# Wide keys written by ScalarE from PSUM instead of by GpSimd, in a four-layer decoder kernel

**Trace summary.** One profiled execution on the slowest core, in us unless ns is written; L12 is line 12 of the kernel. 1 busy time (PEld: TensorE's weight loads), 2 busy tenths in 40 slices (PEclk: granted clock), 3 DMA queues, 4 the chain that ended last, 5 costly groups with the idle time before them and its releaser, 6 DMA issues.

```text
span 1631.6 us, 30882 instructions
## 1 busy us (share of the span) xinstructions
PE 1273.6 (78%) x12244; PEld 921.0 (56%) x12244; DVE 992.6 (61%) x3020; ACT 833.2 (51%) x1555; POOL 347.8 (21%) x674
## 2 busy tenths in 40 slices
PE   2788885687777789887786999776797888867778
PEld 1455553355554577655554777544575675545568
DVE  7856564455567556565576655656665646676642
ACT  0355654235337863343659544337656543477572
POOL 4133332312112221120212211112122112112110
PEclk9999996598798789997787999887797999977988
DMA  8140001006500000232300003330200050220000
GB/s 284 53 183 1 2 1 61 1 1 139 115 7 1 1 3 3 67 73 60 65 2 1 3 3 67 67 65 20 46 1 4 1 122 13 66 65 2 1 4 4
DMA packets 75578, 68.50 MB, mean 42 GB/s; under 512 B 3485, under 2 KB 71205, under 8 KB 74921
## 3 DMA queue, kind: packets, MB, share of 16 engines
q1 hardware_dynamic: 74426, 64.07, 15.7%
q10 hardware_dynamic: 1008, 2.46, 0.4%
HBM read 40.27 MB, written 26.21 MB: 41 GB/s over the span
## 4 chain that ended last, share of the span: by engine, by line
PE 46%; ACT 15%; DVE 13%; issue 3%; DMA 2%; POOL 1%; SPq 0%; DVEq 0%; POOLq 0%
PE own L691 6%; PE own L699 6%; PE own L562 4%; DVE nmax L917 4%; PE core L543 4%; PE core L510 4%; ACT sx L1294 3%; PE own L683 3%; PE core L489 2%; PE core L523 2%; ACT L1486 1%; PE own L446 1%; DVE pT L931 1%; ACT sx L1364 1%; ACT sx L1365 1%
## 5 line engine op out<-in xcount | busy, mean ns | idle before, releaser
L1294 ACT ACTIVATE sx<-core 128x1024 f32<-128x1024 f32 x160 | 157.1, 1023 | 167.6 <-PE core L543 124.4
L1028 DVE SCALAR_TENSOR_TENSOR x<-own,gate,x 128x128 f32<-128x128 f32 x384 | 130.9, 347 | 141.8 <-PE own L699 108.0
L1523 POOL TENSOR_SCALAR rs<-mv 128x1 f32<-128x1 f32 x192 | 46.2, 241 | 656.5 <-DVE mv L882 656.3
L699 PE MATMUL own<-later,pT 128*128 128x128 f32 x1024 | 150.7, 296 | 28.0 <-ACT pT L1329 27.4
L917 DVE TENSOR_REDUCE nmax<-core 128x16 f32<-128x2048 f32 x64 | 146.4, 2287 | 39.5 <-PE core L510 39.0
L699 PEld LDWEIGHTS own<-later,pT 128*128 128x128 f32 x1024 | 134.5, 205 | 46.9 <-ACT pT L1329 41.0
L562 PE MATMUL own<-sx,v 128*32 128x128 f32 x3072 | 130.7, 302 | 38.6 <-ACT sx L1294 36.2
L691 PE MATMUL own<-xnT,later 128*128 128x128 f32 x1024 | 150.0, 295 | 7.2 <-DVE x L1028 6.7
L691 PEld LDWEIGHTS own<-xnT,later 128*128 128x128 f32 x1024 | 133.2, 204 | 26.2 <-DVE x L1028 14.8
L1532 POOL TENSOR_TENSOR kX<-qk,first 128x512 f32<-128x512 f32 x80 | 84.4, 1056 | 233.2 <-ACT qk L1257 122.4
L510 PE MATMUL core<-kX,qk 32*128 32x256 f32 x1280 | 103.4, 441 | 37.7 <-issue 15.7
(11 more groups left out here) (292 smaller groups left out, 2587.1 us busy)
## 6 DMA issues: line engine op xcount, KB each, us to landing
sx<-shift SPq DMA_DIRECT2D x64, 256.0 KB, 4.8
shift<-sx SPq DMA_DIRECT2D x32, 384.0 KB, 4.9
shift<-pT SPq DMA_DIRECT2D x32, 384.0 KB, 5.0
later<-in_butterfly SPq DMA_DIRECT2D x18, 512.0 KB, 6.7
later<-in_later SPq DMA_DIRECT2D x1, 7207.5 KB
pT<-in_later ACTq DMA_DIRECT2D x2, 1024.0 KB, 5.3
first<-in_first SPq DMA_DIRECT2D x1, 1066.5 KB
out<-x_all SPq DMA_DIRECT2D x16, 64.0 KB, 1.5
```

The source lines that it names most:

```text
L699: last = nc.tensor.matmul(own[u][:, 0:128], plane(hidden[u], c), field("L3_ffn_W2")[:, a:a + 128], start=(c == 0), stop=(c == 3))
L1028: return nc.vector.scalar_tensor_tensor(out=x[u][:, :], in0=y, scalar=gate[u][:, e:e + 1], in1=x[u][:, :], op0=ALU.mult, op1=ALU.add)
L1294: nc.scalar.activation(halves_of(sx[u])[:, half], halves_of(core)[:, half], ACT.Exp, scale=HSCALE)\
```

**Timings so far.**

- time, median of 3: 1633.69 us
- profiled execution: 1633.41 us, span 1631.6 us, granted TensorE clock 0.87
- PE (TensorE matmul): 1273.6 us busy, 78% of the span
- DVE (VectorE): 992.6 us, 61%
- ACT (ScalarE): 833.2 us, 51%
- POOL (GpSimd): 347.8 us, 21%
- chain that ended last: PE 46%, ACT 15%, DVE 13%, issue 3%, DMA 2%, POOL 1%

**Task.**

```python
x = x + L0_attn(ln(x))            # causal, rotary positions, 16 heads
x = x + L0_xattn(ln(x), ctx)      # retention
x = x + L0_ffn(ln(x))             # butterfly MLP
x = x + L1_attn(ln(x))            # filter and code, no heads
x = x + L1_xattn(ln(x), ctx, mask)# 16 heads, masked
x = x + L1_ffn(ln(x))             # 8 linear experts, top 2
x = x + L2_attn(ln(x))            # 16 heads, relative positions
x = x + L2_xattn(ln(x), ctx)      # 16 heads, relu on q, k and v
x = x + L2_ffn(ln(x))             # 16-head attention + 8 experts, top 2
x = x + L3_attn(ln(x))            # 16 heads, cosines, arccos kernel
x = x + L3_xattn(ln(x), ctx)      # one head
x = x + L3_ffn(ln(x))             # 8 MLP experts of 512, top 2
# an attention of 16 heads: softmax(q_h @ k_h.T * scale) @ v_h for h in range(16)
```

**Modification.** ScalarE now writes the wide keys straight from PSUM, one activation for each head of a group, with the column of zeros and ones as the scale. The narrow keys are no longer copied, and in the geodesic attention the narrow unit keys neither. GpSimd's two expansion functions go, with their semaphores; TensorE waits for `k_ready` in their place. The sequences of all engines are replaced by others (most of their rows are cut here).

```diff
@@ -62,84 +62,83 @@
 ORDER_FIRST = {
     "gpsimd":
-        "231032132010332233322213012011100013032233322213102011100013032233322213102011100031302232110010",
+        "30312021330203231301002221113333030202010122213113330300020222121113133002021121",
...
 ORDER_OTHERS = {
...
     "sync":
-        "33330000222211113023333100002222111132033332122200001111323333022221000011113201",
+        "22202000111133332102222111130000333321222201111300003333212222011113000033331203",
...
@@ -228,7 +227,6 @@
         q_ready = lane_sems("q_ready")
         k_ready = lane_sems("k_ready")
         v_ready = lane_sems("v_ready")
-        expanded = lane_sems("expanded")
         bd_psum = lane_sems("bd_psum")
         bd_ready = lane_sems("bd_ready")
         bd_out = lane_sems("bd_out")
@@ -496,7 +494,6 @@
 
             def scores(self, u, mask=None, relative=False):
 
-                self.wait(expanded[u])
                 if relative:
                     self.wait(bd_back[u], 64)
                 self.take_core(scores_taken[u] if relative else max_ready[u], 1)
@@ -547,7 +544,7 @@
 
             def cosines(self, u):
 
-                self.wait(expanded[u])
+                self.wait(k_ready[u])
                 self.take_core(scores_taken[u], 2)
                 for g in range(4):
                     rows = group_rows(g)
@@ -773,7 +770,7 @@
                 yield self.norm_transpose(u)
                 yield self.cross_queries(u, name)
                 self.wait(q_ready[u])
-                self.seen.next(k_ready[u])
+                self.wait(k_ready[u])
                 yield from self.attention(u, *masks)
 
             def masked_attention(self, u):
@@ -1251,10 +1247,18 @@
             def value_heads(self, u, kind=ACT.Copy):
                 return nc.scalar.activation(value_slots(u)[:, :, :, 0:HDIM], in_pairs(own[u][:, 0:128]), kind)
 
+            def wide_keys(self, u, kind=ACT.Copy):
+                keys = own[u][:, 256:512].rearrange("q (p k) -> q p k", p=PLANES)
+                wide = kX[u][:, :].rearrange("q (p j k) -> q p j k", p=PLANES, j=2)
+                for j in range(2):
+                    last = nc.scalar.activation(wide[:, :, j, :], keys, kind, scale=head_of_two[:, j:j + 1])
+                return last
+
             def take_queries_keys(self, u):
 
                 self.wait(qk_psum[u])
-                nc.scalar.copy(qk[u][:, :], own[u][:, :]).then_inc(k_ready[u], 1)
+                nc.scalar.copy(qk[u][:, 0:256], own[u][:, 0:256])
+                self.wide_keys(u).then_inc(k_ready[u], 1)
 
             def take_values(self, u):
                 self.wait(v_psum[u])
@@ -1262,7 +1266,7 @@
 
             def take_cross_keys_values(self, u, kind=ACT.Copy):
                 self.wait(kv_psum[u])
-                nc.scalar.activation(qk[u][:, 256:512], own[u][:, 256:512], kind).then_inc(k_ready[u], 1)
+                self.wide_keys(u, kind).then_inc(k_ready[u], 1)
                 self.value_heads(u, kind).then_inc(v_ready[u], 1)
 
             def take_cross_queries(self, u, kind=ACT.Copy):
@@ -1278,7 +1282,7 @@
                                                     bias=field(bias)[:, p:p + 1])
                     if out is qvT:
                         last.then_inc(q_ready[u], 1)
-                nc.scalar.copy(qk[u][:, 256:512], own[u][:, 256:512]).then_inc(k_ready[u], 1)
+                self.wide_keys(u).then_inc(k_ready[u], 1)
 
             def position_scores(self, u, p):
 
@@ -1343,7 +1347,11 @@
 
             def take_unit_rows(self, u):
                 self.wait(qk_psum[u])
-                nc.scalar.copy(qk[u][:, 0:256], own[u][:, 0:256]).then_inc(k_ready[u], 1)
+                nc.scalar.copy(qk[u][:, 128:256], own[u][:, 128:256])
+                wide = by_head(kX[u][:, :], 4)
+                for g in range(4):
+                    last = nc.scalar.activation(wide[:, g, :], own[u][:, 0:128], ACT.Copy, scale=head_of_four[:, g:g + 1])
+                last.then_inc(k_ready[u], 1)
 
             def cosine_logs(self, u, half):
 
@@ -1524,21 +1532,6 @@
                 self.wait(rstd_ready[u])
                 nc.gpsimd.tensor_tensor(rs[u][:, 1:2], rs[u][:, 0:1], minus_half[:, :], ALU.pow).then_inc(rstd_ready[u], 1)
                 self.seen.next(rstd_ready[u])
-
-            def expand(self, u):
-
-                self.wait(k_ready[u])
-                keys = qk[u][:, 256:512].rearrange("q (p k) -> q p k", p=PLANES)
-                nc.gpsimd.tensor_tensor(kX[u][:, :].rearrange("q (p j k) -> q p j k", p=PLANES, j=2),
-                                        keys[:, :, None, :].to_broadcast([128, PLANES, 2, SEQ]),
-                                        head_of_two[:, None, :, None].to_broadcast([128, PLANES, 2, SEQ]),
-                                        ALU.mult).then_inc(expanded[u], 1)
-
-            def expand_unit_rows(self, u):
-
-                self.wait(k_ready[u])
-                nc.gpsimd.tensor_tensor(by_head(kX[u][:, :], 4), over_heads(qk[u][:, 0:128], 4), per_head(head_of_four),
-                                        ALU.mult).then_inc(expanded[u], 1)
 
             def log_difference(self, u):
                 self.wait(logs_ready[u])
@@ -1620,7 +1613,6 @@
                     for i in range(ROUNDS):
                         yield p.first_load(u, i)
                         yield p.norm(u)
-                        yield p.expand(u)
                         yield p.norm(u)
                         yield p.norm(u)
                         yield p.store(u, i)
@@ -1955,21 +1947,15 @@
                         yield p.load(u, i)
                         yield p.norm(u)
                         yield p.norm(u)
-                        yield p.expand(u)
                         yield p.norm(u)
                         yield p.norm(u)
-                        yield p.expand(u)
                         yield p.norm(u)
-                        yield p.expand(u)
                         yield p.norm(u)
-                        yield p.expand(u)
                         yield p.norm(u)
                         p.seen.next(var_ready[u])
                         p.seen.next(rstd_ready[u])
-                        yield p.expand_unit_rows(u)
                         yield p.log_difference(u)
                         yield p.norm(u)
-                        p.seen.next(k_ready[u])
                         yield p.norm(u)
                         yield p.store(u, i)
 
```

More of the change, by code:

```diff
@@ L68 @@
     "tensor":
-        "432103321213323232113023323022313200103130212032104032420130231203130132231212321010300231213202"
-        "302313012310202313013231121021320013013203023120123210103020313231023213012312020103231323011210"
-        "23120013013023023102123210103002313231023231031210202103231320112101210010001011000",
+        "301243330332012130130213023323031203100202323021202101214113034012003231231203310123203023103213"
+        "023131032001303120332010212312302103120013321230301223301300321312020230230130120332012021120303"
+        "12001231213312020312310231300312120310321030220313120320120211020121201211112212111",
     "vector":
[L73 to L77, removed]
+        "301233444444404034142434340421442414301013242444444404343424043424341434434343434341430404442424"
+        "402020424040401010422021231323314323111310100013030222022223010131122111031031233333233331001333"
+        "300033000300220313122222202020012110030131111100222223232031232031113113333132001213333003030003"
+        "000122313000022020222022231103022221121211121110332021111331313331333200121333000000000122122200"
+        "022221212111111111222111",
     "scalar":
-        "321032133221133032223001213003301222031332121120003312230231021033311212200130302312112003301322"
-        "0321120033311212200310302312112000331322032110203311212100001100",
+        "302133032101332012330002232302311110002321231301203302132311000333202121312001303222033130103122"
+        "0023013032212103020113132021233030121310020231302212100211112211",
 }
@@ L83 @@
     "gpsimd":
-        "310310223301201230332100213231003322003211323003101232201021333123300013001322230220112103311223"
-        "310022131032032311203212001220110333133222132210003203022111033113002321221310033223020311201210"
-        "01333103322210223132132000200331112201133021023113020321102301123020101130210101",
+        "203201312013201230132123102312021201031002223211132100030211033323120313202103212130102223023111"
+        "021323100102033330213013221032102311030222321110013223110000233310321033012013210312023301302303",
@@ L87 @@
     "sync":
-        "33330000222211113023333100002222111132033332122200001111323333022221000011113201",
+        "22202000111133332102222111130000333321222201111300003333212222011113000033331203",
     "tensor":
-        "301233130130130120230212320132303010213012230330330031033123001230123010322123302132103302121020"
-        "102132200312332312310313223030303302301010312332032230231220030330233210310230132201203300103201"
```

(59 more changed lines are left out.)

**Predicted.** The prediction took no single engine to fill the kernel: four lanes share in-order engines, with TensorE busy 78% of the span. Its terms, +8 - 5 - 12 - 12, about -21 us from 1634, gave 1612 us, range 1585 to 1638.

**Outcome.** Change in run time: +2.5%.

The kernel became slower: 1672.9 us median (four runs, 1668.9 to 1677.2) against 1632.4 us, a ratio of 1.025 with a 95% interval of 1.021 to 1.029, some 40 us. Times and ratios are of fast executions; one kernel, with short activations under the new sequences, had two slow ones of nine, which its median does not hold.

A forecast was written before the change was run, and what follows sets the result against it.

The forecast's parts named there:

- More work on ScalarE, some 52 us, of which 8 show: ScalarE writing wide keys adds about 52 us (833 to 885); at its 15% of the chain, some 8 us shows.
- The rival that made this the way to a slower kernel: ScalarE work delays activations TensorE awaits, 17 us showing; VectorE's relief falls in slack; about 1645 us, chance of slower 0.14.
- Keys ready sooner, 5 us: Attention keys come 0.5 to 0.67 us sooner, some 50 us over all lanes, at most 12 us; 5 counted.
- VectorE freed of GpSimd's operations, 12 us: Without the 96 GpSimd expansions VectorE is held up less; up to 60 us exposed, 12 us gained at the end.
- Norms sooner and sequences that fit the new lengths, 12 us of gain: GpSimd's queue gives other lanes' norms sooner and new lane orders fit new lengths: 12 us, the least certain term.
- the other terms of the sum: ScalarE's added work +8 us, keys ready sooner -5 us, VectorE freed of GpSimd's expansions -12 us.

**Why the prediction was wrong.**

Forecast was 1612 us, 21 us faster; measured was 1672.9 us against 1632.4, 40 us slower. The main cause of the outcome is not the wide keys but the new sequences of layers 1 to 3: the new code with the old sequences took 1640.6 us (+0.43%), the old code with the new sequences 1695.8 us (+3.8%), and with the old sequences put back in layer 0 alone nothing was won (1676.0 us).

- **More work on ScalarE, some 52 us, of which 8 show.** Right. ScalarE went from 833 to 884 us. The sum came out in part by luck: a 256-column piece with the column as its scale took 483 ns and not the 386 it was priced at, but two behind each other overlap and took 0.84 us. Extra scaled copies in the kernel before, 39 us of ScalarE time with nothing else changed, cost 0.33%, about 5 us. The rival that made this the way to a slower kernel (17 us of it showing, 1645 us) doesn't explain the outcome either.
- **Keys ready sooner, 5 us, and VectorE freed of GpSimd's operations, 12 us.** Right as a mechanism for VectorE, wrong as a gain. With the sequences unchanged VectorE's busy time fell by 21 us (992.6 to 971.9) when the 96 expansions went; the step had exposed up to 60 us to them. Still the kernel stood at 1.0043, no lower than the one that carried extra ScalarE load without any relief (1.0033). Both gains together were nothing that could be measured, some 6 us at the most; keys ready sooner were not measured by themselves. VectorE was idle for 39% of the kernel before, and its relief most likely fell in that time, which no run shows directly. The Trainium skill, "SBUF — State Buffer", section "SBUF: two separate sides", says that GpSimd and some VectorE operations take a shared port pair by an exclusive lock. The trace agrees, with a normalization of 2.37 us beside a GpSimd operation of 2.35 us, where the median of this normalization is 0.35 us.
- **Norms sooner and sequences that fit the new lengths, 12 us of gain.** This step failed, and in its sign. It took for granted that sequences replaced together with the code would be at least as good on the chip as the old ones. They cost 2.1% with the new code, 34 us. For the code alone the other terms of the sum give 9 us of gain, and 7 us of loss was measured.

How they cost it: the activations of one lane's geodesic attention (logarithms, hyperbolic and arc tangents, exponentials of 1024 columns) hold ScalarE for 11 us and more. In the kernel after, four waits of TensorE, of 8.53, 6.29, 9.11 and 11.13 us, end with a small ScalarE copy or exponential of another lane that stands behind such a block. The old code under the new sequences has the same four within 0.3 us each; the kernel before has none above 6.6 us in these layers. Summed by what TensorE waits for, four small ScalarE results went from 11 to 47 us, while its own work stayed at 1274 us. The order shows the same: between the arc tangents and the last exponential of the first three blocks the old sequences put 8 steps of other lanes, the new ones 1. The count alone doesn't decide it, as over all 16 blocks it is 55 against 47, and the first block of the old sequences holds one such step and keeps ScalarE for 16 us. VectorE idles 6 to 9 us in all ahead of the sums of kernel values under the old sequences, and 47 us under the new. With the long activations cut to 8 columns under both sequences, the gap between them fell from 34 to about 6 us, which ties the loss to these blocks.

Moving seven ScalarE steps ahead shortened three of the waits by 10.7 us in sum (to 4.28, 4.08 and 4.86 us) and the time not at all. Behind the first of them the next input of TensorE hung on VectorE, which stood at the same lane's sum, and 3.9 us of the 4.3 came back there; for the others that is not shown. What stays open is which steps of which engines would have to move together. Also open is how much of the 3.8% with the old code comes from where I put the expansions in GpSimd's new sequence: TensorE waits 14.0 us for wide keys there, against 1.6 before.

**What to carry to other kernels.**

When a change of code comes with a new static order of the engines, treat them as two changes, and time the new code under the old order: here one was worth +0.4% and the other +2.1%. In kernels whose engines take several lanes in a fixed order, look first at the longest stretch that one engine does without a break, and at what the other engines' next steps wait for meanwhile. Removing load from an engine that has idle time may be worth nothing that can be measured, even where its busy time falls by 21 us; only an experiment tells.

**What the runs showed of the hardware that was not expected.**

- The granted clock of TensorE fell in a stretch in which it waited: in the kernel after, four matmuls of one line and shape (L437) took 0.61 us at 505.91 us and 1.06 us at 523.70, behind a wait of 8.53 us. From 495 to 505 us the granted clock was 1.00 (2.4 GHz), from 515 to 525 us 0.50 (1.2 GHz).
- Cutting 157 us of ScalarE's busy time (882 to 725) out of the new code under the old sequences gained only 1.9%, about 31 us, though ScalarE had 18% of that chain.
